# Loading and casting the packed q, k, v weights by parts instead of by contraction halves

**Trace summary.** The page is one execution under the profiler, slowest core; times in us unless marked ns, Lnnn a source line. Parts: engine busy times, 40 slices in busy tenths (PEclk is TensorE's granted clock), DMA queues, the critical chain, the costliest instruction groups (busy, mean ns, idle before and its releaser), DMA issues.

```text
span 111.1 us, 2167 instructions; the slowest of 8 cores (109.7 to 111.1 us)
## 1 busy us (share of the span) xinstructions
PE 101.8 (92%) x844; PEld 85.3 (77%) x844; DVE 74.6 (67%) x179; ACT 51.2 (46%) x120; POOL 42.3 (38%) x40
## 2 busy tenths in 40 slices
PE   0976899959999999899999999999999999999990
PEld 0435789946426766499999999999999879799990
DVE  0395673979999798994555754949999837724211
ACT  4045999999503403545331343516977321242100
POOL 7002848979607996444980420000381000000000
DMA  2999999980000200000000110000000000000011
GB/s 27 277 251 298 321 247 247 356 303 22 3 0 3 66 28 6 0 0 6 0 0 0 24 23 6 0 0 0 0 9 0 0 0 6 0 0 0 0 53 47
DMA packets 3034, 7.30 MB, mean 66 GB/s; under 512 B 464, under 2 KB 1360, under 8 KB 2768
## 3 DMA queue, kind: packets, MB, share of 16 engines
q1 hardware_dynamic: 2880, 7.09, 22.0%
q10 hardware_dynamic: 144, 0.07, 0.3%
HBM read 6.76 MB, written 0.26 MB: 63 GB/s over the span
## 4 chain that ended last, share of the span: by engine, by line
PE 75%; DVE 10%; DMA 7%; issue 2%; ACT 2%; SPq 1%; DVEq 0%
PE bank L1040 9%; PE bank L1039 9%; PE bank L1038 9%; PE bank L1206 8%; DMA qkv_f<-wqkv 7%; PE bank L1388 6%; PE bank L1053 4%; PE bank L1078 3%; PE bank L1221 3%; PE bank L1164 3%; PE bank L1354 2%; PE bank L1073 2%; PE bank L1074 2%; PE bank L1277 2%; PE bank L1230 2%
## 5 line engine op out<-in xcount | busy, mean ns | idle before, releaser
L1206 PE MATMUL bank<-q_heads,kT 128*128 128x512 f32 x24 | 12.1, 605 | 0.0
L597 ACT ACTIVATE h_hi<-bank 128x512 fp32r<-128x512 f32 x10 | 6.0, 600 | 12.6 <-PE bank L1040 10.8
L1038 PE MATMUL bank<-dn_hi,h_hi 128*128 128x256 f32 x40 | 11.4, 286 | 0.0
L1039 PE MATMUL bank<-dn_hi,h_lows 128*128 128x256 f32 x40 | 11.3, 282 | 0.0
L344 DVE SCALAR_TENSOR_TENSOR h_lows<-bank,h_hi 128x512 fp32r<-128x512 f32 x10 | 6.8, 688 | 6.6 <-ACT h_hi L597 6.6
L1040 PE MATMUL bank<-dn_lo,h_hi 128*128 128x256 f32 x40 | 11.2, 281 | 0.0
L1038 PE MATMUL bank<-xT_hi,up_hi 128*128 128x256 f32 (+1 forms) x36 | 10.1, 279 | 0.0
L1039 PE MATMUL bank<-xT_hi,up_lo 128*128 128x256 f32 (+1 forms) x36 | 10.0, 279 | 0.0
L1040 PE MATMUL bank<-xT_lo,up_hi 128*128 128x256 f32 (+1 forms) x36 | 10.0, 278 | 0.0
L393 POOL TENSOR_TENSOR qkv_lo<-qkv_f,qkv_hi 128x256 fp32r<-128x256 f32 x6 | 5.1, 878 | 10.0 <-DVE xn L695 6.8
L277 DVE TENSOR_TENSOR attending<-bank,decay 128x512 f32<-128x512 f32 x12 | 8.0, 683 | 0.2
(11 more groups left out here) (200 smaller groups left out, 290.5 us busy)
## 6 DMA issues: line engine op xcount, KB each, us to landing
up_f<-up_q SPq DMA_DIRECT2D x1, 1024.0 KB, 12.6
dn_f<-dn_q SPq DMA_DIRECT2D x1, 1024.0 KB, 16.0
qkv_f<-wqkv SPq DMA_DIRECT2D x2, 384.0 KB, 6.9
attending<-lora SPq DMA_DIRECT2D x1, 768.0 KB, 9.6
row<-rows SPq DMA_DIRECT2D x1, 576.0 KB, 14.2
xin<-x SPq DMA_DIRECT2D x2, 256.0 KB, 4.0
qkv_f<-wb SPq DMA_DIRECT2D x1, 512.0 KB, 7.6
cst<-table SPq DMA_DIRECT2D x1, 320.0 KB, 7.7
```

The costliest lines, as they stand in the source:

```text
L597: act.activation(h_hi[:, ms, cols_], ps, ACT.Relu).then_inc(s[f"h_hi{k}"], 1)
L1038: pe.matmul(ps, a_hi, b_hi, start=start, stop=False)
L1039: pe.matmul(ps, a_lo, b_hi, start=False, stop=False)
L1206: pe.matmul(S[i % 2][:, :], slot_keys(kT[:, g, :], sl), q_heads[:, g, h0:h0 + nh, QSLICE[sl]], start=True, stop=True).then_inc(s["scores_r ...
```

**Old kernel.**

| what | value |
|---|---|
| median of 3 runs | 113.88 us (113.6 to 113.93) |
| profiled execution, its own time | 113.2 us |
| span of its slowest core | 111.1 us (cores 109.7 to 111.1) |
| TensorE busy | 101.8 us (92%) |
| VectorE busy | 74.6 us (67%) |
| ScalarE busy | 51.2 us (46%) |
| GpSimd busy | 42.3 us (38%) |
| granted TensorE clock, each stretch asked from 2 to 60 us | 1.00 |

**Task.**

```python
x = x + lightning_attention(layernorm(x), Wqkv, bqkv, Wout, bout, slopes)
x = x + ffn(layernorm(x), ...)            # weights of 4 bits, a scale per 64 columns, low-rank additions
x = x + attention_of_random_features(layernorm(x), ...)
x = x + ffn(layernorm(x), ...)            # the same weights again

def lightning_attention(x, ...):          # x: 4 x 512 x 256, 16 heads of 16
    q, k, v = x @ Wqkv + bqkv             # Wqkv: 256 x 768, columns q | k | v
    # per block and head: (q k^T * decay) v + (q * q_decay) S;  S = decay_of_block * S + (k * k_decay)^T v
    return o @ Wout + bout

def dequant4bit(q, scale):
    return (q - 7.5) * repeat(scale, 64)  # the kernel adds lora_a @ lora_b to it: one whole weight
```

**Patch.**

`wqkv` is packed by part, in the order k, q, v, and loaded, cast and split part by part: three loads of 256 KB, three casts of 512 columns a partition, three low parts of one GpSimd instruction each. The cast of q stands between the two halves of the high part of x, that of v behind them. `lora` is rounded in two pieces, the last 256 columns behind `kT`; VectorE's low part of these columns stands behind v. On TensorE `part(0)` and k's transposes move in between the two halves of v, with `part(0)` first; 3 of the 6 small warming matmuls behind the second transposes go. The second load of weights into the same tile waits for 3 low parts instead of 6.

```diff
-            sp.dma_start(qkv_f[:, 0, :], wqkv[:, 0, :]).then_inc(s["qkv_in0"], 16)
+            sp.dma_start(qkv_f[:, PART_K], wqkv[:, PART_K]).then_inc(s["k_in"], 16)
+            sp.dma_start(qkv_f[:, PART_Q], wqkv[:, PART_Q]).then_inc(s["q_in"], 16)
             sp.dma_start(vec[:], cols).then_inc(s["vec_in"], 16)
-            sp.dma_start(qkv_f[:, 1, :], wqkv[:, 1, :]).then_inc(s["qkv_in1"], 16)
+            sp.dma_start(qkv_f[:, PART_V], wqkv[:, PART_V]).then_inc(s["v_in"], 16)
...
-            qkv_low(0, D, 2 * D)
-            qkv_low(1, D, 2 * D)
-            qkv_low(0, 0, D)
-            qkv_low(1, 0, D)
-            qkv_low(0, 2 * D, 3 * D)
+            qkv_low(PART_K)
+            qkv_low(PART_Q)
+            qkv_low(PART_V)
             pool.wait_ge(s["lora_lo"], 2)
-            qkv_low(1, 2 * D, 3 * D)
...
-            act.wait_ge(s["qkv_in0"], 16)
-            act.activation(qkv_hi[:, 0, :], qkv_f[:, 0, :], ACT.Copy).then_inc(s["qkv_hi"], 1)
+            act.wait_ge(s["k_in"], 16)
+            act.activation(qkv_hi[:, PART_K], qkv_f[:, PART_K], ACT.Copy).then_inc(s["qkv_hi"], 1)
             for half in range(2):
                 act.wait_ge(s["tr0"], half + 1)
                 act.activation(xT_hi[:, :, half * 2 * P:(half + 1) * 2 * P], features(T[half]), ACT.Copy).then_inc(s["hi0"], 1)
-                if half == 0:
-                    act.wait_ge(s["qkv_in1"], 16)
-                    act.activation(qkv_hi[:, 1, :], qkv_f[:, 1, :], ACT.Copy).then_inc(s["qkv_hi"], 1)
+                act.wait_ge(s["v_in" if half else "q_in"], 16)
+                act.activation(qkv_hi[:, PART_Q + half], qkv_f[:, PART_Q + half], ACT.Copy).then_inc(s["qkv_hi"], 1)
...
-            act.activation(lora_r, lora_f, ACT.Copy).then_inc(s["lora_hi"], 1)
-
+            act.activation(lora_r[:, 0:HID + D], lora_f[:, 0:HID + D], ACT.Copy).then_inc(s["lora_hi"], 1)
             for m in range(KT):
                 act.wait_ge(s["k_proj"], m + 1)
                 act.activation(kT[:, m, :], M[m][:, :], ACT.Identity, bias=vec[:, V_BQK + KT + m:V_BQK + KT + m + 1]).then_inc(s["kT_ready"], 1)
+            act.activation(lora_r[:, HID + D:L_ALL], lora_f[:, HID + D:L_ALL], ACT.Copy).then_inc(s["lora_hi"], 1)
...
+            lora_low(0, 0, HID)
+            lora_low(1, HID, HID + D)
...                                        (VectorE, behind v_pad and ahead of part(1))
+            dve.wait_ge(s["lora_hi"], 2)
+            lora_low(1, HID + D, L_ALL)
             part(1)
...                                        (TensorE)
-            for pair in range(2):
-                pe.wait_ge(s["kT_ready"], 2)
-                for j in range(2):
-                    for g in range(KT):
-                        ins = pe.transpose(M[pair][:, j * D + g * P:j * D + (g + 1) * P], slot_keys(kT[:, g, :], 2 * pair + j), ident)
-                ins.then_inc(s["k_tr"], 1)
-            part(0)
-            pe.wait_ge(s["qkv_lo"], 6)
+            pe.wait_ge(s["qkv_hi"], 3)
+            pe.wait_ge(s["qkv_lo"], 3)
             for pair in range(2):
                 for j in range(2):
-                    ins = tok(T[pair][:, j * D:(j + 1) * D], xT_hi, xT_lo, tile(2 * pair + j), qkv_hi, qkv_lo, 2 * D, 3 * D)
+                    ins = tok(T[pair][:, j * D:(j + 1) * D], xT_hi, xT_lo, tile(2 * pair + j), qkv_hi[:, PART_V], qkv_lo[:, PART_V], 0, D)
                 ins.then_inc(s["v_proj"], 1)
+                if pair == 0:
+                    part(0)
+                    pe.wait_ge(s["kT_ready"], 2)
+                    for sl in range(SLOTS):
+                        for g in range(KT):
+                            ins = pe.transpose(M[sl // 2][:, sl % 2 * D + g * P:sl % 2 * D + (g + 1) * P], slot_keys(kT[:, g, :], sl), ident)
+                        if sl % 2:
+                            ins.then_inc(s["k_tr"], 1)
```

More of the change, by code:

```diff
@@ L171, in hybrid_block @@
         out_f, out_hi, out_lo = sb("out_f", [P, KT, D]), sb("out_hi", [P, KT, D], F32R), sb("out_lo", [P, KT, D], F32R)
-        qkv_f, qkv_hi, qkv_lo = sb("qkv_f", [P, KT, 3 * D]), sb("qkv_hi", [P, KT, 3 * D], F32R), sb("qkv_lo", [P, KT, 3 * D], F32R)
-        wb_f, wb_hi, wb_lo = (t[:, :, 0:WB] for t in (qkv_f, qkv_hi, qkv_lo))
+        qkv_f, qkv_hi, qkv_lo = sb("qkv_f", [P, 3, KT, D]), sb("qkv_hi", [P, 3, KT, D], F32R), sb("qkv_lo", [P, 3, KT, D], F32R)
+        wb_f, wb_hi, wb_lo = (t[:, 0:2].rearrange("p s k c -> p (s k c)").rearrange("p (k c) -> p k c", k=KT) for t in (qkv_f, qkv_hi, qkv_lo))
+        PART_K, PART_Q, PART_V = range(3)
         wo_f, wo_hi, wo_lo = out_f, out_hi, out_lo
@@ L235, in hybrid_block @@
         s = {}
-        for n in ("ident_in table_in masks_in x_in0 x_in1 x_in2 qkv_in0 qkv_in1 vec_in row_in lora_in up_in dn_in out_in wb_in wo_in table2_in moved_in0 moved_in1 "
+        for n in ("ident_in table_in masks_in x_in0 x_in1 x_in2 k_in q_in v_in vec_in row_in lora_in up_in dn_in out_in wb_in wo_in table2_in moved_in0 moved_in1 "
                   "y_out0 y_out1 lora_hi lora_lo bias_r sel_r slopes_neg exps_small exps decay_ready qkv_hi qkv_lo "
@@ L369, in _ @@
             sp.dma_start(dn_f[:].bitcast(I32), dn_q).then_inc(s["dn_in"], 16)
-            sp.wait_ge(s["qkv_lo"], 6)
+            sp.wait_ge(s["qkv_lo"], 3)
             sp.dma_start(wb_f, wb).then_inc(s["wb_in"], 16)
@@ L389, in _, with qkv_low @@
             pool.memset(v_pad[:], 0.0).then_inc(s["v_zero"], 1)
-            def qkv_low(kt, c0, c1):
-                pool.wait_ge(s["qkv_hi"], kt + 1)
-                pool.tensor_tensor(qkv_lo[:, kt, c0:c1], qkv_f[:, kt, c0:c1], low(qkv_hi[:, kt, c0:c1]), ALU.subtract).then_inc(s["qkv_lo"], 1)
+            def qkv_low(part):
+                pool.wait_ge(s["qkv_hi"], part + 1)
+                pool.tensor_tensor(qkv_lo[:, part], qkv_f[:, part], low(qkv_hi[:, part]), ALU.subtract).then_inc(s["qkv_lo"], 1)
             pool.wait_ge(s["xn0"], SLOTS)
-            qkv_low(0, D, 2 * D)
-            qkv_low(1, D, 2 * D)
-            qkv_low(0, 0, D)
-            qkv_low(1, 0, D)
-            qkv_low(0, 2 * D, 3 * D)
+            qkv_low(PART_K)
+            qkv_low(PART_Q)
+            qkv_low(PART_V)
             pool.wait_ge(s["lora_lo"], 2)
-            qkv_low(1, 2 * D, 3 * D)
             def causal(hq):
@@ L739, in _, with lora_low @@
                               ALU.mult, ALU.add).then_inc(s["sel_r"], 1)
+            def lora_low(second, c0, c1):
+                dve.scalar_tensor_tensor(out=lora_r[:, c0:c1], in0=low(lora_r[:, c0:c1]), scalar=cst[:, C_LOW + second:C_LOW + second + 1], in1=lora_f[:, c0:c1],
+                                         op0=ALU.mult, op1=ALU.add).then_inc(s["lora_lo"], 1)
             dve.wait_ge(s["lora_hi"], 1)
             dve.wait_ge(s["table_in"], 16)
-            for first, (c0, c1) in enumerate(((0, HID), (HID, L_ALL))):
-                dve.scalar_tensor_tensor(out=lora_r[:, c0:c1], in0=low(lora_r[:, c0:c1]), scalar=cst[:, C_LOW + first:C_LOW + first + 1], in1=lora_f[:, c0:c1],
-                                         op0=ALU.mult, op1=ALU.add).then_inc(s["lora_lo"], 1)
+            lora_low(0, 0, HID)
+            lora_low(1, HID, HID + D)
             def part_scaled(i):
@@ L791, in states_begin @@
                 dve.wait_ge(s["masks_in"], 16)
-                dve.wait_ge(s["lora_lo"], 2)
+                dve.wait_ge(s["lora_lo"], 3)
                 dve.wait_ge(s["u_ready"], SLOTS)
@@ L1122, in part @@
                     pe.wait_ge(s["v_ready"], SLOTS)
+                elif i == 4:
+                    pe.wait_ge(s["lora_lo"], 3)
                 if i:
@@ L1145, in _ @@
                 cols_ = slice(half * 2 * P, (half + 1) * 2 * P)
+                pe.wait_ge(s["qkv_hi"], 1)
                 for kt in range(KT):
-                    if half == 0 and kt == 1:
-                        keep_busy(O[0], 2)
-                    pe.wait_ge(s["qkv_hi"], kt + 1)
                     for m in range(KT):
-                        pe.matmul(M[m][:, cols_], qkv_hi[:, kt, (KT + m) * P:(KT + m + 1) * P], xT_hi[:, kt, cols_], start=half == 0 and kt == 0, stop=False)
+                        pe.matmul(M[m][:, cols_], qkv_hi[:, PART_K, kt, m * P:(m + 1) * P], xT_hi[:, kt, cols_], start=half == 0 and kt == 0, stop=False)
+                if half == 0:
+                    keep_busy(O[0], 1)
+            pe.wait_ge(s["qkv_lo"], 1)
             for kt in range(KT):
-                pe.wait_ge(s["qkv_lo"], kt + 1)
                 for m in range(KT):
-                    pe.matmul(M[m][:, :], qkv_lo[:, kt, (KT + m) * P:(KT + m + 1) * P], xT_hi[:, kt, :], start=False, stop=False)
+                    pe.matmul(M[m][:, :], qkv_lo[:, PART_K, kt, m * P:(m + 1) * P], xT_hi[:, kt, :], start=False, stop=False)
             pe.wait_ge(s["lo0"], 2)
             for m in range(KT):
-                feat_by_low(M[m][:, :], qkv_hi, (KT + m) * P, slice(0, N)).then_inc(s["k_proj"], 1)
```

(22 more changed lines are left out.)

**After the run.** The edit cost 2.8% of the run time.

The change made the kernel slower: 117.33 us median (116.91 to 117.73, 4 runs), and 1.0275 times the kernel before (95% interval 1.023 to 1.032; the quotient of the two medians, 1.030, lies within it). The prediction was 113.3 us with a range of 112.7 to 114.0 us.

A forecast was written before the change was run, and what follows sets the result against it. Bounds: the weights' second half, then VectorE's unbroken run through state part 1. Part 0 about 1.2 us earlier, less 0.35 to 0.4 for lora and 0.2 to 0.3 if q lands late, left 0.4 to 0.8: 113.3 us, range 112.7 to 114.0.

The forecast's parts named there:

- The price of the low part of lora's last 256 columns: On VectorE ahead of state part 1: this last third of lora was to cost 0.35 to 0.4 us.
- State part 0 earlier by 1.2 us: On VectorE: with k's weights landing first, part 0 was to start about 1.2 us earlier.
- the products with low parts: On TensorE: products using low parts were to begin at about 10.95 instead of 12.74 us, 1.8 us earlier.
- A shift of state part 2 reaches the end: Behind TensorE's wait for part 1's end at 24.30 us: nearly all TensorE, so a shift there should reach the end.
- Lora's first low parts do not hold part 0: On VectorE: they were to shrink from 2.23 to about 1.9 us, end near 16.5 us, not holding part 0.
- ScalarE is 0.3 us later with q: On ScalarE: q's work was to come some 0.3 us later, which the scores should not feel.
- The way to a slower kernel that was named: At the loads: lora lands over a microsecond later, part 0 waits for it, 114.2 us; slower by over 0.3%: 0.13.

**Why the prediction was wrong.**

The prediction said faster by 0.4 to 0.8 us; the change made the kernel 1.0275 times slower, 117.33 against 113.91 us. The main cause is one piece of the change: the low part of lora's last 256 columns, which VectorE now makes between v and state part 1. It is held by GpSimd's mask of q, TensorE's wait ahead of state part 2 grows from at most 1.25 us to between 1.65 and 3.11 us, and in or behind it the granted clock falls from 2.4 to 1.2 GHz on six of eight cores. That piece alone, put into the kernel before, gave 1.0282 times its time; with the piece moved some 6 us earlier in the changed kernel, the time was 1.0002 of that before.

- **The price of the low part of lora's last 256 columns (mis-sized).** It was counted at 0.35 to 0.4 us. That is what it takes where GpSimd rests (0.40 us). Where it was put it took 0.47 to 1.93 us, because it ended only about 0.3 us behind the GpSimd mask in progress, which runs up to 2.75 us; with masks cut to 0.82 us (1.05 us the longest) it took at most 0.79 us. The price was that of the same work in another place, without a look at what GpSimd does where it goes. The kernel before already showed the hold: on the core of its page the two low parts of lora took 2.23 us, begun 0.49 us before a GpSimd instruction ended, and 1.95 us on the five cores where none ran. The Trainium skill, "SBUF — State Buffer", section "SBUF: two separate sides", states that a VectorE operation with two SBUF inputs and a GpSimd operation that reads SBUF exclude each other for the whole instruction (SBUF is the on-chip memory both work on). The trace agrees: the low part reads two SBUF tensors and was held, while `v_pad` (v with its bias), with one input in PSUM, kept its 1.41 us under the same masks.
- **The clock behind the wait (not foreseen).** The prediction treated a wait of TensorE as time lost once. With that low part as late as ever but 14 small matmuls in the wait, no clock fell there and the kernel took 1.0038 times the time before: of 3.1 us lost on the slowest core, about 2.7 us goes with the half clock. On a typical core the share is smaller, by the median spans of 110.5 us before, 113.8 us with the change and 111.9 us with the wait filled: about 1.9 of 3.3 us. The Trainium skill, "TensorE: Matmul & The Clock Gate", section "What's actually happening", says that "the default state is throttled, and activity releases the throttle". The trace agrees as far as a fall and a release go: 1.00 ahead of the wait, 0.50 in or behind it, and 1.00 again, with TensorE at work, from 27.6 to 30.5 us on the six cores. A wait of the same length does not always bring the fall: 2.25 us left one core at 1.00, and 1.25 us went with a fall on two of eight cores of the kernel with the low part moved away, where waits of 0.40 and 0.90 us stood ahead of it.
- **State part 0 earlier by 1.2 us (wrong).** That gain was to come from k's weights landing first. It was worked out from the page, which is that of one core, on which k's matmuls waited 0.99 us for the second half of the weights. On six others that wait was none to 0.74 us, and 1.32 us on the last. With the low part moved to a place ahead of part 0, so that the loads by part and the new order on TensorE are the main things left, part 0 starts at 17.14 us in the median of the cores, against 17.20 us before. With the change TensorE is tied to x instead: on the six cores without an early fall part 0 starts 12.61 to 12.67 us behind VectorE's first work on x, where it was 12.61 to 13.78 us before. On the page's core that distance was 13.46 us, so even there it leaves a gain of only 0.8 us; the products with low parts, too, began at 12.57 us there, not at the 12.74 us that the prediction took.
- **A shift of state part 2 reaches the end (right in the main, and it went the other way).** Part 2 starts at 25.1 us in the median of the cores with the change and at 23.5 us before. With the wait filled and the clock held it starts at 25.2 us, and the median span is 1.4 us longer than before, so most of the 1.8 us reached the end.
- **Lora's first low parts do not hold part 0; ScalarE is 0.3 us later with q (right).** They took 1.68 us, against about 1.9 us foreseen, and ended at 16.34 us on core 0, where part 0 began at 19.14 us. The masks of q on ScalarE began at 18.8 us in the median of the cores, 18.4 us before, and no matmul of the scores is shown waiting for them.
- **The way to a slower kernel that was named (lora's load lands late, and part 0 waits for it) is not what happened.** Part 0 followed v's matmuls without a recorded wait for lora.

**What to carry to other kernels.**

Before an instruction is moved on VectorE, look at what GpSimd runs at that moment and at how many SBUF tensors the instruction reads: its price can be the rest of a GpSimd instruction. Price a wait of TensorE by what it does to the clock as well as by its length, above all where a wait of some 1.2 us is there already. And read a gain at the start of a kernel on all cores, since the page shows the slowest one, whose loads may be the late ones. Where a change hits every core, look at the median span as well as at the slowest core: here the slowest core showed 0.4 us of a delay that cost a typical core 1.4 us.

**What was not expected of the hardware.**

The first dip of the clock on the page after has the same form: on cores 0 and 1 x came late (VectorE's first work on it began at 5.23 and 5.15 us), TensorE waited 1.52 and 1.94 us for it behind its warming matmuls, and the clock stood at 0.50 for about 3 us. The loads by part do not seem to make x late: with weights loaded by part in three further profiles its first half came at 3.70 to 4.72 us, with the loads of before at 3.69 to 4.68 us. In the kernel with the low part moved away one core shows the same: the first half of x came at 4.10 us but VectorE could begin the second only at 5.97 us, TensorE waited 1.45 us, and the clock fell for about 3 us.

The slowest core carries more of the half clock than the others. In each of the four runs of the change it has a mean clock of 0.970, as core 0 has with its two dips, and a span of 115.0 to 115.9 us; the cores at 0.98 to 0.99 span 112.2 to 114.4 us. In the profiled run the early dip is one of the two on the slowest core; how often it is in the other three is not on record, and what it adds was not tried by itself.
